# Scan products packed into quadrants and stacked rows, with a new order of steps on all engines

### What is the reference?

```python
x = x + scan_block(attention_1(x))            # x: 64 x 64 x 256, float32
x = x + expert_ffn(attention_2(x))            # 8 experts, the one with the largest gate is taken

def scan_block(x):                            # E2 = 512 channels, N = 16 states
    x_in, z = split(rmsnorm(x) @ in_proj_w);  x_in = silu(x_in)
    a = sigmoid(x_in @ A_proj_w + A_proj_b)   # decay of every token and channel
    B, C = x_in @ B_proj_w, x_in @ C_proj_w
    for t in range(S):                        # within each sequence
        h = a[t][:, None] * sigmoid(A_base) * h + B[t][None, :] * x_in[t][:, None]
        y[t] = h @ C[t]
    return residual + ((y + D * x_in) * silu(z)) @ out_proj_w
```

### What does the change do?

The four sum products of the scan become pairs of levels stacked in the output rows: one 128 x 128 product holds two levels of one sequence, its input being the high part of the log in the sequence's own rows and the low part in the other sequence's rows (`nl_stacked`). ScalarE therefore writes the high part once for each sequence and takes each exponential in two halves of 64 partitions. `G` keeps only the two blocks within a sequence, side by side in 256 columns, and the level products become four 64 x 64 quadrants for a pair of levels in two PSUM banks, so that the output of every second level lies in the other sequence's partitions and VectorE takes it in two halves. The steps of all engines are put in a new order, and the turns of the PSUM banks with them (their lists of before and after are cut here to TensorE's).

```diff

@@ -88,12 +88,13 @@
         masks.append(same & (r // (2 * m) == t // (2 * m)) & ((r // m) % 2 == 0) & ((t // m) % 2 == 1))
     parts["neg_count_b"] = -np.stack(count_b, 1)
     parts["neg_count_c"] = -np.stack(count_c, 1)
-    parts["scan_mask"] = np.concatenate(masks, 1)
+    parts["scan_mask"] = np.concatenate([np.tile(a[0:S, 0:S], (2, 1)) for a in masks], 1)
     parts["level_rows"] = (tok[:, None] // LVW == np.arange(NLV)[None, :]) * 1.0
     parts["rank"] = np.broadcast_to(NE - np.arange(NE), (P, NE))
 
     parts["distance"] = (S - 1 - tok)[:, None]
-    parts["sums"] = np.concatenate(sums, 1)
+    stacked = [np.tile(a[0:S, 0:S], (2, 1)) for a in sums]
+    parts["sums"] = np.concatenate(stacked, 1)
     at, n = {}, 0
     for name, a in parts.items():
         at[name] = (n, a.shape[1])
@@ -105,57 +106,59 @@
 
 ORDER = {
     "pe": """
-        c.oT@5 a.O@2 b.E0@3 b.G@3 b.E1@3 b.E2@3 a.xt@1 a.W@2 b.E3@3 b.m0@3 b.m1@3 c.ex2@5 a.kv@1 c.PT0@4
-        c.PT1@4 b.m2@3 c.O@4 b.m3@3 a.q0@1 c.ex3@5 b.xt@2 c.W@4 c.eb@5 b.x@2 b.yT@3 c.ct@4 b.z@2 c.lg@4
-        c.ex0@4 b.out@3 a.q1@1 a.S0@1 c.xt@3 a.S1@1 b.xiT@2 c.kv@3 c.q0@3 c.q1@3 c.kT@3 b.a0@2 b.a1@2 c.qs@3
-        c.S0@3 c.qt@3 c.S1@3 b.gt@2 a.PT0@1 a.PT1@1 c.ex1@4""",
+        c.ex0@5 b.a0@3 c.ex1@5 c.xt@4 b.a1@3 c.kv@4 c.q0@4 c.q1@4 c.kT@4 b.gt@3 a.kv@1 c.S0@4 a.PT0@2 c.qs@4
+        a.PT1@2 c.oT@5 c.qt@4 c.S1@4 b.G@3 a.O@2 c.ex2@5 a.q0@1 b.E0@3 b.E1@3 b.E2@3 a.W@2 b.E3@3 a.q1@1
+        c.ex3@5 b.m0@3 a.S0@1 c.PT0@4 c.PT1@4 a.S1@1 b.xt@2 c.O@4 b.m1@3 b.x@2 c.eb@5 c.W@4 b.z@2 b.yT@3
+        a.xt@0 c.ct@4 b.xiT@2 b.out@3 c.lg@4""",
...
 RESULTS = {
     "act": {"rstd": "rstd_l rstd", "rms": "ss r_l r", "xs": "xl xs", "zs": "zl zs", "kr": "kr_l kr kn",
-            "qr": "qr_l qr0 qr1 qr2", "rstd2": "rstd2_l rstd2", "O0": "O00 O01", "O1": "O10 O11", "nl": "nh nl", "BT": "BT CD0 CD1 CD2 CD3"},
+            "qr": "qr_l qr0 qr1 qr2", "rstd2": "rstd2_l rstd2", "O0": "O00 O01", "O1": "O10 O11", "nl": "nh0 nh1 nl", "E0": "E0u0 E00 E10", "E1": "E0u1 E01 E11",
+            "E2": "E20 E30", "E3": "E21 E31", "BT": "BT CD0 CD1 CD2 CD3"},
     "dve": {"a.st": "st mv", "c.st": "st mv", "K": "K0 K1", 
             "mx": "mx mx0", "den": "sum den rden", "st2": "st2 mv2", "a.c": "cn c", "c.c": "cn",
-            "BC": "Bt Ct", "nh": "nl",
+            "BC": "Bt Ct", "nh": "nl0 nl1", "t1": "t1a t1", "t3": "t3a t3",
             "lg": "lb lm ld", "oh": "eq em oh"},
...
@@ -365,13 +368,13 @@
         xiT = parts("xiT", [P, KE, P])
         yT = sb("yT", [P, KE, P])
         nl = yT[:, :, :].rearrange("p k n -> p (k n)")
-        nl_parts = parts("nl", [P, E2])
+        nl_stacked = [sb(f"nl_seq{b}", [P, E2], F32R) for b in range(BT)]
         ae = nl
         Bt = sb("Bt", [P, NLV, LVW])
         Ct = sb("Ct", [P, NLV, LVW])
         BTt = sb("BTt", [P, P])
         CD = sb("CD", [P, NLV, P])
-        Gm = sb("Gm", [P, NLV, P])
+        Gm = sb("Gm", [P, NLV, S])
         Ef = [sb(f"Ef{l}", [P, E2]) for l in range(NLV)]
         u = [sb(f"u{l}", [P, E2]) for l in range(NLV)]
         E0u = u[0]
...
@@ -791,28 +794,37 @@
                 def G(t):
                     pe.wait_ge(*banks.free("b.G", t))
                     pe.wait_ge(*act.at("CD3", t))
-                    pe.matmul(banks["b.G"][:, :], BTt[:, :], CD[:, :, :], start=True, stop=True)\
-                      .then_inc(p.done("G"), 1)
-
-                def E(l):
-                    def run(t):
-                        pe.wait_ge(*banks.free(f"b.E{l}", t))
-                        if l == 0:
-                            pe.wait_ge(*dve.at("nl", t))
-                        for n, part in enumerate(nl_parts):
-                            mm = pe.matmul(banks[f"b.E{l}"][:, :], sums[:, l * P:(l + 1) * P], part[:, :],
-                                           start=n == 0, stop=n == 1)
-                        mm.then_inc(p.done(f"E{l}"), 1)
-                    return run
-
-                def mix(l):
-                    def run(t):
-                        pe.wait_ge(*banks.free(f"b.m{l}", t))
-                        if l == 0:
+                    for b in range(BT):
+                        seq = slice(b * S, (b + 1) * S)
+                        mm = pe.matmul(banks["b.G"][seq, 0:NLV * S], BTt[:, seq], CD[:, :, seq], start=True, stop=True)
+                    mm.then_inc(p.done("G"), 1)
+
+                def E(n):
+                    pair, b = n // BT, n % BT
+
+                    def run(t):
+                        pe.wait_ge(*banks.free(f"b.E{n}", t))
+                        if n == 0:
+                            pe.wait_ge(*dve.at("nl1", t))
+                        pe.matmul(banks[f"b.E{n}"][:, :], sums[:, pair * P:(pair + 1) * P], nl_stacked[b][:, :],
+                                  start=True, stop=True).then_inc(p.done(f"E{n}"), 1)
+                    return run
+
+                def mix(pair):
+                    def run(t):
+                        straight, crossed = 2 * pair, 2 * pair + 1
+                        pe.wait_ge(*banks.free(f"b.m{pair}s", t))
+                        pe.wait_ge(*banks.free(f"b.m{pair}x", t))
+                        if pair == 0:
                             pe.wait_ge(*dve.at("Gm", t))
-                        pe.wait_ge(*pool.at(f"u{l}", t))
-                        pe.matmul(banks[f"b.m{l}"][:, :], Gm[:, l, :], u[l][:, :],
-                                  start=True, stop=True).then_inc(p.done(f"m{l}"), 1)
+                        pe.wait_ge(*pool.at(f"u{straight}", t))
+                        pe.wait_ge(*pool.at(f"u{crossed}", t))
+                        for unit, l in (("s", straight), ("x", crossed)):
+                            for b in range(BT):
+                                seq, side = slice(b * S, (b + 1) * S), b if unit == "s" else 1 - b
+                                mm = pe.matmul(banks[f"b.m{pair}{unit}"][side * S:(side + 1) * S, :],
+                                               Gm[seq, l, :], u[l][seq, :], start=True, stop=True)
+                        mm.then_inc(p.done(f"m{pair}"), 1)
                     return run
 
                 def yT_(t):
...
@@ -1062,7 +1074,10 @@
                 def log_a(t):
                     act.wait_ge(*dve.at("ag", t))
                     act.wait_ge(*p.at("E3", t - 1))
-                    act.activation(nl_parts[0][:, :], ae[:, :], ACT.Ln).then_inc(a.done("nh"), 1)
+                    for b in range(BT):
+                        seq = slice(b * S, (b + 1) * S)
+                        act.activation(nl_stacked[b][seq, :], ae[seq, :], ACT.Ln).then_inc(a.done(f"nh{b}"), 1)
+                    act.wait_ge(*a.at("nh1", t))
                     act.activation(nl[:, :], ae[:, :], ACT.Ln).then_inc(a.done("nl"), 1)
 
                 def BT_(t):
@@ -1073,19 +1088,24 @@
                         rows = slice(l * LVW, (l + 1) * LVW)
                         act.copy(CD[rows, l, :], banks["b.gt"][rows, P:2 * P]).then_inc(a.done(f"CD{l}"), 1)
 
-                def E0u_(t):
-                    act.wait_ge(*p.at("E0", t))
-                    act.wait_ge(*pool.at("y0", t - 1))
-                    act.activation(E0u[:, :], banks["b.E0"][:, :], ACT.Exp).then_inc(a.done("E0u"), 1)
-
-                def E(l):
-                    def run(t):
-                        act.wait_ge(*p.at(f"E{l}", t))
-                        act.wait_ge(*dve.at(f"t{l}", t - 1))
-                        if l:
-                            act.wait_ge(*pool.at(f"u{l}", t - 1))
-                        act.activation(Ef[l][:, :], banks[f"b.E{l}"][:, :], ACT.Exp, scale=-1.0)\
-                           .then_inc(a.done(f"E{l}"), 1)
+                def E(n):
+                    pair, b = n // BT, n % BT
+                    seq = slice(b * S, (b + 1) * S)
+
+                    def run(t):
+                        act.wait_ge(*p.at(f"E{n}", t))
+                        if n == 0:
+                            act.wait_ge(*pool.at("y0", t - 1))
+                        for i in range(2):
+                            l = 2 * pair + i
+                            src = banks[f"b.E{n}"][i * S:(i + 1) * S, :]
+                            if l == 0:
+                                act.activation(E0u[seq, :], src, ACT.Exp).then_inc(a.done(f"E0u{b}"), 1)
+                            if b == 0:
+                                act.wait_ge(*dve.at(f"t{l}", t - 1))
+                                if l:
+                                    act.wait_ge(*pool.at(f"u{l}", t - 1))
+                            act.activation(Ef[l][seq, :], src, ACT.Exp, scale=-1.0).then_inc(a.done(f"E{l}{b}"), 1)
                     return run
 
                 def yT_(t):
...
@@ -1327,8 +1347,10 @@
                 def nh(t):
                     dve.wait_ge(*act.at("nl", t))
                     dve.wait_ge(*p.at("E3", t - 1))
-                    dve.tensor_tensor(nl_parts[1][:, :], nl[:, :], nl_parts[0][:, :].bitcast(F32), ALU.subtract)\
```

(89 more changed lines are left out.)

### Where does the old version spend its time?

How to read it: one execution, slowest core, us unless ns; L and a number is a source line. 1 busy time by engine, 2 the same in 40 slices (tenths; PEclk the granted TensorE clock), 3 DMA queues, 4 the chain that set the end, 5 groups by cost and what they waited for, 6 DMA issues and landing times.

```text
span 1789.7 us, 32945 instructions
## 1 busy us (share of the span) xinstructions
PE 1608.3 (90%) x11663; PEld 1270.8 (71%) x11663; DVE 1279.9 (72%) x2536; ACT 910.2 (51%) x2231; POOL 894.9 (50%) x552
## 2 busy tenths in 40 slices
PE   2159999999999999999999999999999999999875
PEld 2147777777777777777787777777777777787653
DVE  2655677788777777887777777887777778877543
ACT  0125555565555555555555555655555555555421
POOL 1024555664545556654545556645455566545441
PEclk9579999999999999999999999999999999999988
DMA  7110000000000000000000000000000000000000
GB/s 229 53 24 4 8 10 10 10 8 11 10 4 10 11 10 11 7 11 11 10 4 10 11 11 10 8 10 10 5 10 10 10 10 8 11 7 7 4 4 6
DMA packets 40357, 28.19 MB, mean 16 GB/s; under 512 B 19826, under 2 KB 38274, under 8 KB 40196
## 3 DMA queue, kind: packets, MB, share of 16 engines
q1 hardware_dynamic: 40196, 26.09, 5.5%
HBM read 21.37 MB, written 4.71 MB: 15 GB/s over the span
## 4 chain that ended last, share of the span: by engine, by line
PE 57%; POOL 22%; issue 8%; DVE 6%; ACT 1%; POOLq 0%; DVEq 0%; ACTq 0%
PE bank L675 13%; POOL u L1611 7%; PE bank L737 6%; PE bank L629 5%; PE bank L631 5%; PE bank L630 5%; POOL c_prob L1571 5%; POOL c_prob L1580 4%; PE bank L703 4%; POOL c_prob L1586 3%; PE bank L814 3%; PE bank L829 3%; DVE yT L1315 2%; PE bank L716 2%; PE bank L729 2%
## 5 line engine op out<-in xcount | busy, mean ns | idle before, releaser
L1580 POOL TENSOR_TENSOR a_prob<-a_prob,a_mask 128x1024 f32<-128x1024 f32 x32 | 75.8, 2370 | 549.5 <-DVE a_prob L1230 549.5
L1619 POOL TENSOR_TENSOR y<-y,u 128x512 f32<-128x512 f32 x128 | 163.0, 1273 | 9.7 <-DVE u L1352 2.4
L1611 POOL TENSOR_TENSOR u<-xe,Ef 128x512 f32<-128x512 f32 x96 | 158.0, 1659 | 1.2 <-ACT Ef L1087 1.2
L675 PEld LDWEIGHTS bank<-a_xnT,a_wq 128*128 128x128 f32 x1024 | 126.2, 195 | 16.2 <-issue 14.1
L814 PE MATMUL bank<-u,Gm 128*128 128x512 f32 x256 | 131.1, 616 | 4.2 <-POOL u L1611 4.2
L675 PE MATMUL bank<-a_xnT,a_wq 128*128 128x128 f32 x1024 | 126.8, 278 | 0.0
L675 PE MATMUL bank<-c_xnT,c_wq 128*128 128x128 f32 x1024 | 126.5, 283 | 0.0
L675 PEld LDWEIGHTS bank<-c_xnT,c_wq 128*128 128x128 f32 x1024 | 120.4, 197 | 2.3
L737 PE MATMUL bank<-a_wo,a_prob 128*128 128x256 f32 x512 | 118.4, 385 | 2.8 <-ACT a_prob L990 2.7
L1571 POOL TENSOR_TENSOR c_prob<-c_prob,c_bias 128x1024 f32<-128x1024 f32 x32 | 89.9, 2809 | 57.5 <-DVE c_prob L1234 57.5
L629 PE MATMUL bank<-w_e_hi,cT_hi 128*128 128x512 f32 x256 | 117.8, 460 | 0.8 <-ACT Ef L1087 0.8
(11 more groups left out here) (290 smaller groups left out, 4517.5 us busy)
## 6 DMA issues: line engine op xcount, KB each, us to landing
a_xin<-in_x SPq DMA_DIRECT2D x32, 128.0 KB, 2.1
xres<-in_x SPq DMA_DIRECT2D x32, 128.0 KB, 2.7
out<-acc SPq DMA_DIRECT2D x32, 128.0 KB, 1.7
a_wq<-in_L_cond_Wq SPq DMA_DIRECT2D x1, 1024.0 KB, 4.8
a_wo<-in_L_cond_Wo SPq DMA_DIRECT2D x1, 1024.0 KB, 6.3
c_wq<-in_L_cond_Wq SPq DMA_DIRECT2D x1, 1024.0 KB
c_wo<-in_L_cond_Wout SPq DMA_DIRECT2D x1, 1024.0 KB
u<-in_L_ffn_expert_w SPq DMA_DIRECT2D x3, 256.0 KB, 4.2
```

The costliest lines, as they stand in the source:

```text
L675: mm = pe.matmul(bank(f"q{half}")[:, m * P:(m + 1) * P], X.wq[:, k, hp * P:(hp + 1) * P], X.xnT[:, k, :], start=k == 0, stop=k == KD - 1)
L1580: pool.tensor_tensor(X.prob[:, :, :], X.prob[:, :, :], X.mask[:, :].unsqueeze(1).broadcast_to([P, H, S]), ALU.add)\
L1611: pool.tensor_tensor(u[l][:, :], xi[:, :], (E0u if l == 0 else Ef[l])[:, :], ALU.mult)\
L1619: pool.tensor_tensor(y[:, :], y[:, :], tm[l][:, :], ALU.add).then_inc(g.done(f"y{l}"), 1)
```

### How long did it take before?

| what | value |
|---|---|
| median of three runs | 1785.05 us (1784.17 to 1789.12) |
| profiled execution, its own time | 1791.45 us |
| its span | 1789.7 us, 32945 instructions |
| TensorE matmul (PE) busy | 1608.3 us, 90% |
| TensorE weight load (PEld) busy | 1270.8 us, 71% |
| VectorE (DVE) busy | 1279.9 us, 72% |
| ScalarE (ACT) busy | 910.2 us, 51% |
| GpSimd (POOL) busy | 894.9 us, 50% |
| chain that ended last | PE 57%, POOL 22%, issue 8%, DVE 6%, ACT 1% |

### What was expected?

TensorE's work was taken to bound the kernel to within 1.68 us a tile; 32 tiles x 3.0 = 96 us saved, so 1785 - 96 = 1689 us, and with some waits 1693 us, range 1648 to 1742.

### Faster or slower?

Change in run time: -4.6%.

The kernel after takes 1704.3 us (median of four runs, 1701.22 to 1712.07) against 1786.84 us before: a ratio of 0.9543, 95% interval 0.9511 to 0.9574, or 82 us less. The forecast was 1693 us.

What follows compares the result with a forecast made beforehand.

Steps and rivals of the forecast that it cites:

- 3.0 us of TensorE's work less in a tile: TensorE, each tile: level products 1.9, G about 0.5, sum products 0.9 us saved, less 0.3 for array-shape changes.
- idle time unchanged at 1.68 us: TensorE, each tile: the new order may shrink or widen its 1.68 us of idle time; kept as it was.
- all four level products at 0.98 us: Scan on TensorE: four levels cost 3.9 us; packed as two groups of quadrants 2.0, a saving of 1.9 us.
- the added VectorE operations: VectorE: three more operations of 0.68 us, less half of Gm's, 1.7 us a tile; busy near 40.6 us, under the tile.
- The rival that the prediction named: Chain from decay to scan output sets the tile: gains 5.2, loses 3.0 us, 1855 us; chance of slower 0.07.

### Why the prediction held, and where its account was wrong

The main cause of the gain is the new order, not the packing. With the old products in the new order the kernel takes 1735.4 us, 51 of the 82 us. The stacked sums add 22.6 us to that (1712.8 us with them and without quadrants), the quadrants the last 8.5 (1704.3 us), hardly clear of the noise. The shares of the packing hold in this sequence only: the new order with quadrants and without stacked sums takes 1762.8 us, 27 more than the new order alone. In the old order the packing, with the few moves that it forces, cost 78 us (1864.6 us).

*The size.* The forecast was 1693 us, 1648 to 1742; the kernel took 1704.3. The sum said 3.0 us of TensorE's work less in a tile, and idle time unchanged at 1.68 us. The tile's busy time fell from 48.98 to 46.15 us, and the idle time rose to 1.91. Both errors are small, so that the tile came out at 48.06 us for a forecast 47.7. Within the 3.0 us one term was too large: the prediction priced all four level products at 0.98 us, 3.9 in all, from two that stood singly, but the other two followed one another and took 1.47 us together from start to start, so that the four took 3.4:

```profile
948.01 1.88 PE L814 MATMUL bank<-u,Gm 128*128 128x512 f32 x4
949.48 0.64 PE L629 MATMUL bank<-w_e_hi,cT_hi 128*128 128x512 f32 x1
```

The quadrants take 2.05 us, so that 1.4 us were saved there and not 1.9.

*The step that failed: TensorE's idle time of 1.68 us a tile, kept as it was.* The prediction said that the new order may shrink or widen it, and kept it without a reason. It stayed only as the difference of two large effects, and that the forecast came so near is luck in this term. The new order by itself took the idle time to almost nothing: with the old products TensorE is busy for 599.5 of 600 us and the tile takes 49.05 us, 1.6 less than before. The packing brought the idle time back. Without the quadrants the tile takes 48.4 us at 598.4 of 600 us busy; the quadrants (with the halved G, and counted to the modelled ends of the matmuls) then take 2.1 us off TensorE's busy time, and 1.8 of them return as waits, 1.16 us of it for the normalised scan input that VectorE delivers.

*Why the quadrants pay so little.* The prediction put the added VectorE operations on an engine with slack. On average it has slack, 12 us a tile, but the second level's product, now two halves of 0.69 us, stands directly ahead of that scan input. With that product in one operation again (which takes its output for the other sequence) the kernel took 1684.8 us: 0.70 us out of the chain was worth 0.61 us a tile. The halves are not all of that wait: the operation that writes the scan input takes 1.28 us there, beside POOL, against 0.83 without the quadrants and 0.35 with POOL idle, and moving it clear of POOL was not tried. The rival that the prediction named, a chain through ScalarE and VectorE that sets the tile, is thus real; it takes back most of the quadrants' gain rather than making the kernel slower.

*Why VectorE became faster with more to do.* The prediction added 1.7 us and expected 40.6 us; the trace has 36.2. In the old order four operations stood where POOL was at work, 7.6 us a tile; they take 2.4 after. Two of these, the maximum against zero and the subtraction of the row maximum, lie in the softmax chain of the second attention. That this, and not only TensorE's work, sets the time is shown by one wait: the kernel after with its old eight sum products takes 1762.8 us, with these two steps at 1.20 and 2.24 us beside POOL; with POOL held back until the subtraction is done they take 0.18 and 1.23 us and the kernel 1697.8 us, level with the kernel after. So what the stacked sums gave beside the quadrants was less TensorE's saving than that their slower half exponentials keep POOL waiting while VectorE needs the way clear. Without the quadrants there is no such clash: in the new order with all products old VectorE's subtraction starts just ahead of POOL's scaling and takes 1.28 us in the mean, and there the stacked sums' 22.6 us come from TensorE, which is busy throughout. Whether the same wait on POOL would help the kernel after was not tried.

*What stays open.* In the kernel before, VectorE stood behind POOL at two places, ahead of the mask product Gm and after the row maximum. Clearing the first alone, by moving two VectorE steps, gave 1806.1 us (runs from 1784 to 1818), clearing the second alone, by holding POOL back, 1784.7, both 1764.8, against 1787.9, 1788.6 and 1785.9 us for the kernel before beside them. So these account for 21 of the order's 51 us. The tile is still 49.87 us there and 49.05 in the new order. Of the 0.82 us between them about 0.34 is idle time of TensorE (it is busy for 595.5 of 600 us there, 599.5 in the new order); the rest is TensorE busy for longer over the same products, and whether that is the grouping of steps by array shape was not isolated.

### What carries over to other kernels?

When an engine is busy for 97% of a tile, take the few per cent of idle time as seriously as the work: here removing the waits gave 51 us and removing work, in the new order, gave 31. A saving on the bound engine turns into a wait as soon as a chain of small steps on a slack engine is as long as the tile, so price added operations by where they stand in that engine's order and not by its average load. Compare the mean time of the same VectorE form at all its places in the trace: one that takes two to thirteen times as long beside POOL is waiting, and either its place or a wait on POOL's side can mend it, but where two such chains lay side by side, as in the kernel before, the time moved only with both mended.

### What did the runs show of the hardware?

A VectorE operation on 16 elements a partition takes 0.175 us alone and 1.20 us beside POOL's products in SBUF; the subtraction of 1024 elements takes 1.23 and 2.24 to 2.27 us. Which engine lost hung on which had started: with POOL's scaling 0.1 us ahead of VectorE's 16 elements VectorE lost, and with it 0.15 us behind VectorE's subtraction POOL's scaling lost and took 2.21 instead of 1.27 us. POOL loses in another place too: its addition of the bias takes 2.82 us in the old order and 2.39 in the new.

An operation on 64 partitions costs what one on 128 costs, with 512 elements a partition in both: 689 against 686 ns for VectorE's products of the levels in the kernel after, 590 (after) against 582 ns (before) for ScalarE's exponential. The Trainium skill, "TensorEngine Tiling (Array Packing)", section "PSUM Bottleneck", warns that tiling speeds up TensorE and not the emptying of PSUM; this trace agrees, with those numbers.

In the packing in the old order the mean granted clock of TensorE from 500 to 1300 us was 0.97, so for some 6% of that stretch it stood at the lower of its two levels (1.2 of 2.4 GHz). In one tile it was 0.57 from 936 to 940 us, behind three waits of TensorE of 0.96, 1.35 and 1.85 us. In the same stretch of the kernels before and after it was 1.00. An estimate from the mean: if TensorE had work in all that time, the lower clock cost at most 0.03 x 800 = 24 us of these 800. How much of that kernel's loss of 78 us it is was not separated.
